# Attention block with a residual add: another order of the fillings and pick-ups, of the lead-in and of the last batch

## The edit

It reorders the steps of a run, moves fillings between places and changes the pick-up lags in the body. In the lead-in, the second layer of the network moves one run later, the weights of keys and values one run earlier, the first layer's sigmoids and products go ahead of the first weight splits, and two weight loads go ahead of the loads of run 6. For the last batch, the out projection is cut up: part of it is done in the fill places of runs 5 to 7, in four banks of its own, and the rest after run 7; the four extra runs are gone. Two waits are new as well (`qssg_made` on VectorE, `exp_done` on GpSimd).

```diff
-ORDER = [('qk', 0), ('qk', 1), ('fill', 0), ('pt', 0), ('qk', 2), ('qk', 3), ('pt', 1), ('qk', 4),
-         ('fill', 1), ('qk', 5), ('pt', 2), ('qk', 6), ('fill', 2), ('qk', 7), ('pt', 3), ('qt', 0),
+ORDER = [('qk', 0), ('qk', 1), ('fill', 0), ('qk', 2), ('pt', 0), ('qk', 3), ('fill', 1), ('pt', 1),
+         ('qk', 4), ('qk', 5), ('pt', 2), ('qk', 6), ('fill', 2), ('qt', 0), ('qk', 7), ('pt', 3),
          ('fill', 3), ('pv', 0), ('pt', 4), ('pv', 1), ('pv', 2)]
...
 FILL = {
-    0: [[], [('c', 0, -1)], [], [('c+', 0, -1)]],
-    1: [[('q1', 1, 0), ('q1+', 1, 0)], [('q1', 2, 0), ('q1+', 2, 0)], [('c', 1, -1), ('c+', 1, -1)], []],
-    2: [[('q1', 3, 0), ('q1+', 3, 0)], [('c', 2, -1)], [('c+', 2, -1)], [('xt', 0, 1)]],
+    0: [[('c', 0, -1)], [], [('c+', 0, -1)], []],
+    1: [[('q1', 1, 0), ('q1+', 1, 0)], [('q1', 2, 0)], [('q1+', 2, 0), ('c', 1, -1)], [('c+', 1, -1)]],
+    2: [[('q1', 3, 0), ('q1+', 3, 0)], [], [('c', 2, -1), ('c+', 2, -1)], [('xt', 0, 1)]],
     3: [[('xt', 1, 1)], [('c', 3, -1)], [('c+', 3, -1)], [('xt', 2, 1), ('xt', 3, 1)]],
...
-    5: [[('q0', 1, 1), ('q0+', 1, 1)], [('q0', 2, 1), ('q0+', 2, 1)], [], [('q0', 3, 1), ('q0+', 3, 1)]],
+    5: [[('q0', 1, 1), ('q0+', 1, 1)], [], [('q0', 2, 1), ('q0+', 2, 1)], [('q0', 3, 1), ('q0+', 3, 1)]],
...
-DN_AT = [5, 10]
-PN_AT = [5, 18]
-DEN_AT = [5, 14]
+DN_AT = [4, 12]
+PN_AT = [3, 17]
+DEN_AT = [7, 16]
...
-PTS_AT = [3, 6, 10, 10, 15]
+PTS_AT = [2, 6, 10, 11, 16]
...
-QB_AT = 17
-OH_AT = 19
+QB_AT = 16
+OH_AT = 18
 OL_AT = 20
-X_IN_RUN = {3: (3,), 2: (2,)}
-
-STORE_RUN = (0, 2, 3, 4)
+X_IN_RUN = {3: (), 2: (2, 3)}
+
+STORE_RUN = (0, 1, 3, 5)
...
-NET, KV_WEIGHTS = (3, 4, 5), 4
+NET, KV_WEIGHTS = (4, 5, 6), 3
+
+
+END_AT = {(5, 1): [(0, 0, 4)], (6, 1): [(1, 0, 4)], (6, 3): [(0, 4, 6)], (7, 1): [(1, 4, 6), (2, 0, 4)], (7, 3): [(0, 6, 7), (1, 6, 7)]}
...
     batch(B - 1, (B - 1) % 2)
-    for p in range(LAST_RUN + 1):
-        run(B, p, B % 2)
...
+                if is_lead_in(b) and p == 6:
+                    load_weights(KC + 3)
+                    load_weights(KC + 4)
                 if nb is not None:
                     load_bias(nb, np_)
                     turn_q(nb, np_)
-                if is_lead_in(b) and p in (6, 7):
-                    load_weights(KC + p - 3)
...
+            def end_products(t, first, last, odd):
+
+
+                rows = slice(t * P, (t + 1) * P)
+                if first == 0:
+                    claim_end(pe, t)
+                pe.wait_ge(o_drained, at(B - 1, PAIRS, last))
+                for q in range(first, last):
+                    for o, w in ((ot_hi, wo_hi), (ot_hi, wo_lo), (ot_lo, wo_hi)):
+                        pe.matmul(END_BANKS[t][:], o[:, place_of(q, odd), rows], w[:, q, :],
+                                  start=q == 0 and w is wo_hi and o is ot_hi, stop=False)
...
             iterations(pe, run)
+            turn_null_probs(B - 1)
+            for t in range(T):
+                end_products(t, END_DONE[t], PAIRS, (B - 1) % 2)
+                if t == 2:
+                    for i in range(3):
+                        end_null_values(i)
+            end_null_values(3)
...
             act.wait_ge(cols_in, 16 * 4)
+            sigmoids(0)
             hi_weights(0)
             hi_weights(1)
-            sigmoids(0)
             drain_turned(0)
...
                 pool.wait_ge(pn_ready, at(b, H, 2 * p + h + 1))
+                pool.wait_ge(exp_done, at(b, 64, 8 * p + T * (h + 1)))
                 pool.tensor_tensor(den[:, s, :], rs[:, s, :], pn[:, s, :], ALU.add).then_inc(den_ready, 1)
...
             layernorm(0)
             null_key()
+            activations(0)
             lo_weights(0)
             lo_weights(1)
-            activations(0)
...
                     dve.wait_ge(qsq_made, n + 1)
+                    wait(dve, qssg_made, n)
...
             iterations(dve, run)
+            fill_stage("pnt", 0, B - 1, 0)
+            for t in range(T):
+                fill_stage("c", t, B - 1, 0)
+                fill_stage("c", t, B - 1, 1)
```

More of the change, by code:

```diff
@@ L77 @@
 DVE_STAGES = {
[L78 to L90, removed]
-    ('xt', 2): [-13, -8, 2],
[L92 to L96, removed]
+    ('kvn', 0): [-1, 7],
+    ('nn', 0): [6],
+    ('pnt', 0): [6],
+    ('q0+', 0): [0, 9, 11],
+    ('q0+', 1): [2, 6, 12],
+    ('q0+', 2): [-1, 6, 8],
+    ('q0+', 3): [-1, 5, 6],
+    ('q1+', 0): [0, 6, 11],
+    ('q1+', 1): [1, 5, 8],
+    ('q1+', 2): [1, 7, 10],
+    ('q1+', 3): [1, 6, 6],
+    ('xt', 0): [-13, -6, 4],
+    ('xt', 1): [-8, -4, 7],
+    ('xt', 2): [-13, -8, 2],
+    ('xt', 3): [-11, -7, 2],
+    ('c+', 0): [2, 4],
+    ('c+', 1): [2, 3],
+    ('c+', 2): [2, 4],
+    ('c+', 3): [3, 3],
 }
@@ L100 @@
     ('nul+', 0): [-1],
-    ('kvn', 0): [0],
-    ('pnt', 0): [-2],
+    ('kvn', 0): [-4],
+    ('pnt', 0): [0],
     ('xt', 0): [4],
-    ('xt', 1): [2],
+    ('xt', 1): [0],
     ('xt', 2): [-2],
[L106 to L110, removed]
+    ('xt', 3): [1],
+    ('q0+', 0): [1, 9],
+    ('q0+', 1): [-2, 4],
+    ('q0+', 2): [-3, 8],
+    ('q0+', 3): [-4, 5],
     ('q1+', 0): [-2, 8],
-    ('q1+', 1): [-4, 4],
-    ('q1+', 2): [-3, 7],
-    ('q1+', 3): [-1, 5],
+    ('q1+', 1): [-2, 0],
+    ('q1+', 2): [-4, 7],
+    ('q1+', 3): [-2, 6],
 }
 POOL_STAGES = {
[L117 to L120, removed]
+    ('kvn', 0): [2],
+    ('xt', 0): [-10],
+    ('xt', 1): [-10],
+    ('xt', 2): [-17],
     ('xt', 3): [-8],
-    ('c+', 0): [0],
-    ('c+', 1): [0],
+    ('c+', 0): [3],
+    ('c+', 1): [-2],
     ('c+', 2): [1],
@@ L126 @@
     ('q0+', 0): [1, 7],
[L127 to L133, removed]
-}
-DN_AT = [5, 10]
-PN_AT = [5, 18]
-DEN_AT = [5, 14]
+    ('q0+', 1): [0, 5],
+    ('q0+', 2): [2, 6],
+    ('q0+', 3): [1, 6],
+    ('q1+', 0): [0, 1],
+    ('q1+', 1): [3, 5],
+    ('q1+', 2): [0, 5],
+    ('q1+', 3): [2, 2],
+}
+DN_AT = [4, 12]
+PN_AT = [3, 17]
+DEN_AT = [7, 16]
 RR_AT = [8, 19]
 NORM_AT = [9, 18]
-PTS_AT = [3, 6, 10, 10, 15]
+PTS_AT = [2, 6, 10, 11, 16]
 PT_BY_DVE = (1, 2)
 QA_AT = 15
-QB_AT = 17
-OH_AT = 19
+QB_AT = 16
+OH_AT = 18
 OL_AT = 20
-X_IN_RUN = {3: (3,), 2: (2,)}
-STORE_RUN = (0, 2, 3, 4)
+X_IN_RUN = {3: (), 2: (2, 3)}
+STORE_RUN = (0, 1, 3, 5)
 LAST_RUN = STORE_RUN[T - 1]
-NET, KV_WEIGHTS = (3, 4, 5), 4
+NET, KV_WEIGHTS = (4, 5, 6), 3
+END_AT = {(5, 1): [(0, 0, 4)], (6, 1): [(1, 0, 4)], (6, 3): [(0, 4, 6)], (7, 1): [(1, 4, 6), (2, 0, 4)], (7, 3): [(0, 6, 7), (1, 6, 7)]}
+END_DONE = [max([last for l in END_AT.values() for i, _, last in l if i == t], default=0) for t in range(T)]
 def exists(b):
@@ L164, in is_lead_in, with is_end @@
     return isinstance(b, int) and b == -1
+def is_end(b, name):
+    return isinstance(b, int) and b == B - 1 and name.rstrip("+") in ("c", "pnt")
 def pair(b, p):
@@ L181, in fillers @@
         if exists(b + offset):
-            yield name, i, b + offset
+            if not is_end(b + offset, name):
+                yield name, i, b + offset
 def stages(lags, b, p, step):
@@ L403, in build @@
         g_drained = [sem("g_drained0"), sem("g_drained1")]
+        end_pnt_drained = sem("end_pnt_drained"); end_drained = sem("end_drained")
+        end_in = [sem("end_in0"), sem("end_in1")]
         qa_in = [sem("qa_in0"), sem("qa_in1")]; qb_ready = sem("qb_ready")
@@ L442, in drained @@
         def drained(eng, b, name, i):
+            if is_end(b, name):
+                eng.wait_ge(*((end_drained, i + 1) if name == "c" else (end_pnt_drained, 1)))
+                return
             bank, before = g_use(b, name, i)
@@ L453, in rows_turned, with rows_of, claim_end @@
                 drained(eng, b, "xt", t)
+        def rows_of(b, t):
+            return xs[:, t - 2, :] if isinstance(b, int) and b == B - 1 and t >= 2 else res[t % 2][:]
+        def claim_end(eng, t):
+            if t < 2:
+                eng.wait_ge(g_drained[t], max(k // 2 + 1 for (b, name, _), k in G_USES.items() if b == B - 1 and k % 2 == t))
+            else:
+                eng.wait_ge(biased, at(B - 1, 64, 64))
         def claim(eng, b, name, i):
@@ L461, in bank_of @@
         def bank_of(b, name, i):
+            if is_end(b, name):
+                return (END_BANKS[i], end_drained) if name == "c" else (ps_s[0], end_pnt_drained)
             return ps_g[g_use(b, name, i)[0]], g_drained[g_use(b, name, i)[0]]
+        END_BANKS = [ps_g[0], ps_g[1], ps_s[1], ps_s[2]]
         block = ctx.enter_context(nc.Block())
@@ L542, in store @@
                 drained(sp, b, "c", t)
-                sp.dma_start(out[bass.ds(b, 1), t * P:(t + 1) * P, :].rearrange("a p d -> (a p) d"), res[t % 2][:]
+                sp.dma_start(out[bass.ds(b, 1), t * P:(t + 1) * P, :].rearrange("a p d -> (a p) d"), rows_of(b, t)
                              ).then_inc(out_sent[t % 2], 16)
@@ L548, in load_rows @@
                     sp.wait_ge(weights, 1)
-                    wait(sp, out_sent[t % 2], at(b, 16 * (T // 2), 16 * (t // 2)))
```

(38 more changed lines are left out.)

## The computation

```python
def ln(x, g, eps=1e-5): ...            # mean and variance of the row, then a gain
def l2norm(t): ...
def rel_pos_bias(n, ...):              # a small network over distances: two layers of 512, silu, ln
    h = silu(ln(pos @ w0 + b0, g0)); h = silu(ln(h @ w1 + b1, g1)); h = h @ w2 + b2
    return transpose(h[i - j + n - 1], (2, 0, 1))

xn = ln(x, g_norm)
q = (xn @ Wq) -> heads                 # 16 heads of 64
k, v = split(xn @ Wkv)                 # one head
k, v = concat(null_kv, k), concat(null_kv, v)
q, k = l2norm(q) * q_scale, l2norm(k) * k_scale
sim = q k^T * 8 + concat(null_bias, bias)
attn = softmax(where(causal or masked, -max, sim))
out = x + ln((attn @ v) @ Wout, g_out)
```

## The kernel as it stood

| | |
|---|---|
| median of 3 runs | 1149.02 us (1147.59 to 1150.45) |
| profiled execution | 1148.46 us, span 1146.7 us |
| TensorE (PE) busy | 971.7 us, 85% of the span |
| VectorE (DVE) busy | 783.2 us, 68% |
| GpSimd (POOL) busy | 655.9 us, 57% |
| ScalarE (ACT) busy | 597.5 us, 52% |
| granted TensorE clock, mean | 0.966 of full speed |
| chain that ended last | PE 53%, "issue" 15%, DVE 14%, POOL 12%, ACT 4% |

### One profiled run, no edit

One profiled execution on the slowest core, in us unless ns is written; L12 is line 12 of the kernel. 1 busy time (PEld: TensorE's weight loads), 2 busy tenths in 40 slices (PEclk: granted clock), 3 DMA queues, 4 the chain that ended last, 5 costly groups with the idle time before them and its releaser, 6 DMA issues.

```text
span 1146.7 us, 21438 instructions
## 1 busy us (share of the span) xinstructions
PE 971.7 (85%) x5472; PEld 651.6 (57%) x5472; DVE 783.2 (68%) x2118; ACT 597.5 (52%) x1657; POOL 655.9 (57%) x1255
## 2 busy tenths in 40 slices
PE   0656878899898998989898998997898998899978
PEld 0343446557574765556565666555665666557546
DVE  7644665876767675865858675865858675876753
ACT  4152555664456554654457544663447545664560
POOL 5222564866557564854657563855647564866651
PEclk9978888999999999998999999999999999999999
DMA  5101421232513231223412431233412422222421
GB/s 188 46 19 54 108 67 41 56 75 83 121 29 94 74 101 42 64 66 82 108 41 56 111 85 54 56 75 86 106 44 56 112 70 69 56 75 65 102 47 56
DMA packets 104404, 84.29 MB, mean 74 GB/s; under 512 B 72248, under 2 KB 72768, under 8 KB 104272
## 3 DMA queue, kind: packets, MB, share of 16 engines
q1 hardware_dynamic: 104272, 82.78, 27.9%
HBM read 57.56 MB, written 8.43 MB: 58 GB/s over the span
## 4 chain that ended last, share of the span: by engine, by line
PE 53%; issue 15%; DVE 14%; POOL 12%; ACT 4%; DVEq 1%; DMA 1%; POOLq 0%; SPq 0%; ACTq 0%
PE ps_g L749 13%; PE ps_g L641 13%; PE ps_o L727 8%; PE ps_pt L712 7%; POOL pr L1034 5%; PE ps_s L702 4%; PE ps_s L703 3%; DVE pr L1278 2%; DVE qss L1211 2%; POOL rq L963 2%; ACT pr L920 1%; DVE qf L1221 1%; POOL crs L963 1%; PE ps_g L633 1%; DVE cbn L1235 1%
## 5 line engine op out<-in xcount | busy, mean ns | idle before, releaser
L920 ACT ACTIVATE pr<-pr,mn 128x512 f32<-128x512 f32 (+3 forms) x512 | 283.4, 555 | 187.2 <-DVE mn L1278 182.1
L1034 POOL TENSOR_TENSOR pr<-pr,rr 128x128 f32<-128x128 f32 (+3 forms) x512 | 368.6, 750 | 0.0
L1278 DVE CUSTOM_DVE_ANT_0 pr<-ps_s,tb,nsn 128x512 f32<-128x512 f32 (+3 forms) x512 | 267.4, 544 | 92.2 <-PE ps_s L703 83.8
L712 PE MATMUL ps_pt<-ident,pr 128*128 128x128 f32 x1280 | 202.0, 282 | 7.1 <-ACT pts L943 5.3
L702 PE MATMUL ps_s<-ka,qa 128*128 128x512 f16 (+3 forms) x512 | 155.2, 308 | 61.0 <-DVE mn L1278 33.7
L727 PE MATMUL ps_o<-pts,v 128*64 128x512 f32 (+3 forms) x1024 | 173.6, 457 | 20.3 <-DVE pts L1323 8.8
L712 PEld LDWEIGHTS ps_pt<-ident,pr 128*128 128x128 f32 x1280 | 145.5, 143 | 79.4 <-issue 49.9
L943 ACT ACTIVATE pts<-ps_pt 128x512 f32<-128x512 f32 x192 | 112.6, 587 | 128.8 <-PE ps_pt L712 128.1
L963 POOL TENSOR_TENSOR rq<-qssg,half 128x8 f32<-128x8 f32 x64 | 106.5, 1664 | 120.2 <-DVE qssg L1214 120.2
L703 PE MATMUL ps_s<-kb,qb 65*128 65x512 f16 (+3 forms) x512 | 151.1, 306 | 0.0
L702 PEld LDWEIGHTS ps_s<-ka,qa 128*128 128x128 f16 x512 | 50.4, 99 | 139.4 <-issue 65.1
(11 more groups left out here) (144 smaller groups left out, 1479.1 us busy)
## 6 DMA issues: line engine op xcount, KB each, us to landing
tb<-bias_rows SPq DMA_DIRECT2D x64, 512.0 KB, 4.1
xs<-x SPq DMA_DIRECT2D x32, 256.0 KB, 3.7
res<-x SPq DMA_DIRECT2D x32, 256.0 KB, 3.7
out<-res SPq DMA_DIRECT2D x32, 256.0 KB, 3.0
pts<-L_cond_Wq SPq DMA_DIRECT2D x4, 512.0 KB, 5.6
pts<-L_cond_Wout SPq DMA_DIRECT2D x4, 512.0 KB, 3.5
qn<-L_cond_w SPq DMA_DIRECT2D x1, 1024.0 KB, 10.7
qa<-qn SPq DMA_TRANSPOSE x64, 4.6
```

What stands on the lines that cost most here:

```text
L712: mm = pe.transpose(ps_pt[n % 2][:, col + (t - kb_) * P:col + (t - kb_ + 1) * P], pr[:, slot(p, h), at_:at_ + P], ident[:])
L920: act.activation(e, e, ACT.Exp, bias=mn[:, s, t:t + 1], scale=-1.0, accum_out=rs[:, s, t:t + 1]).then_inc(exp_done, 1)
L1034: m = pool.tensor_tensor(e, e, rr[:, s, t:t + 1].broadcast_to([P, S_N[t]]), ALU.mult)
L1278: dve.tensor_tensor_reduce(pr[:, s, S_AT[t]:S_AT[t] + S_N[t]], ps_s[i % SBANKS][:, 0:S_N[t]], tb[p % 2][:, h, 0:S_N[t]], 1.0, nsn[:, t, 2 ...
```

## Measured

New time over old: 0.9937, so faster.

The changed kernel takes 1142.45 us (median of 11 runs, 1140.88 to 1146.56), the kernel before, run beside it, 1150.76 us (1147.33 to 1157.54). The ratio is 0.9937, 95% interval 0.9919 to 0.9955: a gain of about 7 us (the interval spans 5 to 9, and the two medians lie 8.3 apart), where 14 were forecast. The profiled execution took 1142.45 us, span 1140.6 us against 1146.7, and the mean granted clock of TensorE is lower, 0.952 against 0.966.

What follows compares the result with a forecast made beforehand. TensorE was taken to set the pace in the body (busy 113.77 of 125 us) and to wait for others at both ends. Lead-in 7, last batch 3 and body 4 us off 1149 gave 1135 us, range 1119 to 1146.

Steps and rivals of the forecast that it cites:

- The lead-in, forecast 7 us: Start of the program: first network products some 7 us earlier, second layer and Wout load moved; 7 us net, not 16.
- as the forecast feared: Lead-in, counted against the gain: the bias table comes later and the query transposes stand behind the last weight load.
- The last batch, forecast 3 us: End of the program: 18 of 32 pieces, 12.3 us, leave the end for a stretch with 8.45 us idle; net about 3 us.
- a loss for four finishes: End of the program: four finishes of 2.8 us each outlast the last 5.7 us of products, losing some 2.5 us.
- 5.5 forecast as absorbed: Last batch: of 12.3 us of matmuls moved in, 5.5 us were taken as absorbed by idle time.
- The body, forecast 4 us: All batches: same work, short and many waits; half a microsecond a batch gained, 4 us in all, sign not fixed.
- the strongest way to a slower end: Body: TensorE waits at more pick-ups, 2.5 us more in each of eight batches, giving about 1159 us; slower had chance 0.06.

Runs made afterwards that it cites:

- run 6: Not a follow-up kernel: a stretch of each batch, timed between ScalarE's copies of values out of PSUM; in batch 6 11.43 us before the change, 13.78 after.

## Review

### Why the prediction had the right sign and twice the size

The outcome first. The change makes the kernel 0.63% faster (1142.45 against 1150.76 us; ratio 0.9937, 0.9919 to 0.9955). That gain comes from the two ends of the program: with them alone changed the kernel took 1143.40 us, 0.9942 of before (0.9916 to 0.9969), and in the traces of the kernel before and after they gave 3.6 and 2.7 of the 6.1 us between the spans. The new order of the body is better by 1.4 us a batch when TensorE's clock is full, but it opens 3.0 us of idle time at the head of run 6 of every batch, the granted clock falls there from 2.4 to 1.2 GHz, and the run takes 13.8 us instead of 11.4. That hands all of it back: a batch that does not follow a return of the loop takes 126.3 us, against 125.9 to 126.4 before (and 129.0 once). Adding work that does nothing, 44 transposes a batch in the idle stretches of runs 3 and 6, kept the clock at full and gave 124.6 us a batch and 1133.41 us in all. Run 6 then took 12.0 us, so of the 2.4 us that it had grown the clock took 1.7 and the longer waits at most 0.6.

- **The lead-in, forecast 7 us, measured 3.6** by the moment at which the first values of batch 0 are copied out of PSUM (140.3 to 136.8 us). The step that failed is the sizing. The forecast took the start of the bias network's products, read as 29.7 us, as what holds the lead-in, and expected it some 7 us earlier. The first of its transposes started at 27.1 us (a second group started at 29.7, behind a later activation), and at 23.1 after, which is 4 us; and the weight splits and GpSimd's products of 3.3 us each, no longer ahead of the activations, then stood ahead of the rows of x. With the activations put ahead of the splits and nothing else changed, the first transposes of x came 3.0 us earlier and the first values 0.7 us. The later network layer and the earlier weights of keys and values let the query projections start 12 us earlier (76.7 to 64.3 us). But TensorE then waited 8.8 us ahead of the next of them, for VectorE, which had that layer's activations to do first, and the query transposes followed the bias table and the weight loads, as the forecast feared: they went out at 104.8 us and took 6.6 us. The first scores moved by 6.5 us only, from 118.4 to 111.9.
- **The last batch, forecast 3 us, measured 2.7.** The forecast moved 18 of 32 pieces of the out projection into idle time of the last batch and counted a loss for four finishes (layer norm and residual add of one tile of rows) that follow close on one another. This part was right, and in its terms too: batch 7 grew by 6.2 us (12.3 us of products moved in, 5.5 forecast as absorbed, so 6.8 expected), and what follows it shrank from 28.3 to 19.4 us. The end is no longer set by TensorE, whose products end 4.7 us before the last finish does, but by the four finishes in a row, 2.7 us each, as expected from the old trace's 2.8.
- **The body, forecast 4 us (half a microsecond a batch, with no row that fixes the sign), measured 0.** In the traces 2.7 us gained in batches 1 to 6 stand against 2.9 lost in batch 0. (With the ends alone changed batch 0 lost 2.0 us too, 1.9 of them in its run 6 at a clock of 0.74, so that loss is not all the new order's.) This is the larger half of the error, and the step that failed in mechanism: the clock was left out of the sum. The order itself was worth more than forecast, 1.4 us a batch at the full clock. The forecast looked at waits for banks and for copies and asked whether their sum changes; it did not ask where idle time comes to lie and what the clock does about it. The rows for it were in the trace before: run 6, with its empty fillings, already had 2.2 us of waits in three pieces, in batch 6 at the full clock, and in three of the batches 1 to 6 the clock did fall in it (12.0 to 12.3 us instead of 11.4 to 11.7). The move of one query projection from the second to the third fill place of run 5 pushed VectorE's pick-ups into the head of run 6, where the score tiles wait for VectorE. With that projection put back, run 6 took 11.1 to 12.0 us in all but one batch; but run 5 grew by 1.5 us, the slower clock came up in run 3 instead, and the kernel took 1144.57 us, no better than the change as it is (1142.45).
- **The range and the strongest way to a slower end.** The range of 1119 to 1146 held the time because it was 27 us wide: the ends gave 6 us where 10 were forecast, the body nothing. The named danger, TensorE waiting at more pick-ups for 2.5 us a batch, came close to what happened in run 6 alone (2.4 us more), but for another reason, and runs 0 and 3 paid for it (1.2 and 1.3 us less).

The fall of the clock is not tied to a place. With idle transposes in run 6 alone (1138.03 us) it went to run 3, behind a wait of 2.5 us for a bank of PSUM that both orders have; run 3 then took 19.5 us instead of 18.05, and a batch still 126.0 us. Only with both filled was a batch short. The kernel before gained little from the same filling (1146.90 us, 0.9971, interval 0.9944 to 0.9997), because it had the lower clock only now and then; but its runs spread over 13 us (1144.28 to 1157.49), and the changed kernel with both filled over 1 us (1132.57 to 1133.58, 4 runs). Among the 13 runs of the kernel before beside them, the fastest had a mean granted clock of 0.967 and the slowest 0.955. That the clock's falls are what spreads its times fits this, but was not shown, and it cannot be all: filled, it still spread over 6 us (1143.63 to 1149.46), at clocks of 0.969 to 0.974.

The page "TensorE: Matmul & The Clock Gate" of the Trainium skill, section "A second HAM failure mode: psum-queue depth-cycling", describes a kernel whose short idle gaps between groups of products make the clock swing between its two levels. The trace agrees, with waits for VectorE as the gaps: no single one in run 6 was longer than 1.46 us.

Two points stay open. What in the order decides whether the 2.5 us wait in run 3 brings the clock down was not found: of batches 1 to 6 it did in five with run 6 filled and in all with the projection back, and in the changed kernel only in the two behind a return of the loop. And the split between lead-in and body rests on traces of one execution each, beside ratios whose intervals are 4 us wide or more.

### What to carry to other kernels

In a kernel that TensorE bounds, do not only sum its waits: look at where they bunch, and compare the duration of the same instruction before and behind them; four transposes at 1.06 instead of 0.60 us say more than any share. A reordering that gathers idle time into one run can lose its whole gain to the clock, and cheap work put into that idle time can bring it back. Filling one place is not enough: read the granted clock again afterwards, since the fall can go to the next longest wait.

### What the runs showed of the hardware that was not expected

- Work whose result nobody reads made the kernel faster: 44 transposes of 128x128 a batch took the time from 1142.45 to 1133.41 us.
- Each return of the loop over pairs of batches costs 6.4 to 6.8 us in the changed kernel (the batch behind it takes 133.1 us instead of 126.3, and 131.4 and 131.0 instead of 124.6 with runs 3 and 6 filled). With both filled nearly all of it lies in the first run behind the return, 25.0 us instead of 18.5. TensorE's first score product there waits over 3 us for nothing that the profile shows, in all eight kernels traced (3.2 to 3.8 us; 3.4 in the kernel before). The granted clock falls behind it as well: products of 128x512 that take 0.39 us elsewhere take 0.63 up to 516.4 us. The line of the timeline of the changed kernel:

```profile
512.84 0.39 PE L743 MATMUL ps_s<-ka,qa 128*128 128x512 f16 x1 [3.29 <-issue]
```
